# Attention stage: fp32 products of the outputs and fp32 transposes alternate with bf16 matmuls of V, K and Q

**Trace summary.** One profiled execution on the slowest core, in us unless ns is written; L12 is line 12 of the kernel. 1 busy time (PEld: TensorE's weight loads), 2 busy tenths in 40 slices (PEclk: granted clock), 3 DMA queues, 4 the chain that ended last, 5 costly groups with the idle time before them and its releaser, 6 DMA issues.

```text
span 2200.8 us, 33333 instructions; the slowest of 8 cores (2186.4 to 2200.8 us)
## 1 busy us (share of the span) xinstructions
PE 2154.7 (98%) x11729; PEld 1153.3 (52%) x11729; DVE 1063.8 (48%) x1688; ACT 533.6 (24%) x773; POOL 660.5 (30%) x426
## 2 busy tenths in 40 slices
PE   6999999999999999999999999999999999999998
PEld 4666766776676544444444444444444444444443
DVE  6745345445545626525455555534344444444435
ACT  4333234233333422211212121111111211111112
POOL 1135356455545734212222112120112222221113
PEclk9999999999999999999999999999999999999999
DMA  7258447456657994441423324233322444322153
GB/s 208 54 169 252 158 144 242 148 191 208 188 177 196 249 264 162 162 154 53 158 92 127 132 84 170 77 139 132 135 96 93 149 113 150 115 82 115 53 177 125
DMA packets 99842, 324.33 MB, mean 147 GB/s; under 512 B 9520, under 2 KB 16992, under 8 KB 98656
## 3 DMA queue, kind: packets, MB, share of 16 engines
q1 hardware_dynamic: 95072, 313.81, 45.0%
q10 hardware_dynamic: 4608, 8.39, 1.0%
HBM read 236.15 MB, written 86.01 MB: 146 GB/s over the span
## 4 chain that ended last, share of the span: by engine, by line
PE 93%; DMA 2%; DVE 2%; issue 1%; ACT 1%; DVEq 0%; SPq 0%; POOL 0%; ACTq 0%; POOLq 0%
PE PS L1406 28%; PE PS L1407 28%; PE PS L1408 28%; PE PS L1508 3%; PE PS L1515 2%; PE PS L1470 2%; DMA RW<-wv 1%; DMA RW<-fs 1%; PE PS L1492 1%; PE PS L1478 1%; PE PS L1580 1%; PE PS L1528 0%; DVE RH L873 0%; DMA RW<-x_in 0%; POOL RH L710 0%
## 5 line engine op out<-in xcount | busy, mean ns | idle before, releaser
L1406 PE MATMUL PS<-RW,RX 128*128 128x512 bf16 (+1 forms) x1536 | 532.1, 346 | 0.0
L1407 PE MATMUL PS<-RW,RX 128*128 128x512 bf16 (+1 forms) x1536 | 531.8, 346 | 0.0
L1408 PE MATMUL PS<-RW,RX 128*128 128x512 bf16 (+1 forms) x1536 | 531.5, 346 | 0.0
L1082 DVE TENSOR_TENSOR RX<-PS,RX 128x512 f32<-128x512 f32 x352 | 242.0, 690 | 356.9 <-PE PS L1408 355.6
L749 POOL TENSOR_TENSOR RW<-RW 128x512 bf16<-128x512 f32 x128 | 155.5, 1217 | 849.7 <-ACT RW L1378 849.7
L1406 PE MATMUL PS<-RH,RW 128*128 128x512 bf16 x896 | 339.8, 379 | 1.0 <-ACT RH L1249 1.0
L1408 PE MATMUL PS<-RH,RW 128*128 128x512 bf16 x896 | 339.8, 379 | 0.0
L1407 PE MATMUL PS<-RH,RW 128*128 128x512 bf16 x896 | 339.8, 379 | 0.0
L1372 ACT ACTIVATE RW<-RW,b1s 128x512 f32<-128x512 f32 x128 | 92.4, 722 | 937.4 <-DVE RW L1102 937.4
L1406 PE MATMUL PS<-RX,RW 128*128 128x512 bf16 x768 | 294.0, 383 | 3.6 <-DVE RX L844 3.3
L1407 PE MATMUL PS<-RX,RW 128*128 128x512 bf16 x768 | 293.9, 383 | 0.0
(11 more groups left out here) (125 smaller groups left out, 2130.3 us busy)
## 6 DMA issues: line engine op xcount, KB each, us to landing
RW<-w_sc SPq DMA_DIRECT2D x32, 1792.0 KB, 9.8
RX<-w_sc SPq DMA_DIRECT2D x32, 1024.0 KB, 5.4
RW<-fq SPq DMA_DIRECT2D x47, 512.0 KB, 8.8
RW<-fs SPq DMA_DIRECT2D x47, 512.0 KB, 10.2
w_sc<-RH SPq DMA_DIRECT2D x20, 896.0 KB, 5.3
w_sc<-RW SPq DMA_DIRECT2D x12, 896.0 KB, 5.3
w_sc<-RH SPq DMA_DIRECT2D x20, 512.0 KB, 5.0
RH<-fq SPq DMA_DIRECT2D x17, 512.0 KB, 7.0
```

Of the source, the lines that this page charges most:

```text
L1082: vector.tensor_tensor(z, src, z, ALU.add).then_inc(zev, 1)
L1406: tensor.matmul(out, lh, rh_, start=start, stop=False)
L1407: tensor.matmul(out, lh, rl, start=False, stop=False)
L1408: return tensor.matmul(out, ll, rh_, start=False, stop=stop)
```

**Timings so far.**

- time, median of 3 runs: 2207.51 us (2200.62 to 2652.25)
- span of the profiled execution, slowest core (core 2): 2200.8 us
- spans of the 8 cores: 2186.4 to 2200.8 us
- mean granted TensorE clock, by core: 0.990 to 0.993
- TensorE busy: 2154.7 us (98%)
- TensorE weight loads (overlap matmuls): 1153.3 us (52%)
- VectorE / ScalarE / GpSimd busy: 48% / 24% / 30%
- TensorE's share of the chain that ended last: 93%
- TensorE busy, 150 to 1000 us of the span: 835.78 of 850.00 us

**Computes.**

```python
xn = layernorm(x)
# recurrent layer: 16 heads of 64; q, k, v = xn @ Wq.T, xn @ Wk.T, xn @ Wv.T, by heads
qf, kf = softplus(q) + 1e-6, softplus(k) + 1e-6
# over time t, per head:
kv += outer(kf[t], v[t]);  z += kf[t]
out[t] = (qf[t] @ kv) / (qf[t] . z + 1e-6)
s = out @ Wo.T
# feed-forward: weights dequantized from int
h = layernorm(xn) * gamma + beta
g = silu(xn + 0.5 * (silu(h @ W1 + b1) @ W2 + b2))
result = x + s * g
```

**Change tried.** Single matmuls of a product can now be issued on their own (`mm1`, with `j` from 0 to 23 in place of halves). Each of the 16 output products is followed by one V matmul where the unit has a tile in its last place; in the other units (3, 11, 19, 27 to 31) six of K's matmuls stand between them, one after every second output product. Each of the eight transposes of a unit is followed by one Q matmul (after the last Q, by one of Wo; the four of `turn` in unit 31 stay as they were). `v_slots` gives the last place to units 4 to 10, 12 to 18 and 20 to 26, where before it was units 5 to 10, 13 to 18 and 21 to 26, and the first place also to units 11, 19 and 27. No product is added or removed. `proj_q`, `proj_k` and `wo_mm` are changed as `proj_v` is.

```diff
@@ v_slots
-        for u, places in enumerate([(0, 3), (0, 1, 3), (0, 1, 3), (0, 1, 3), (0, 1, 3), (0, 3)]):
+        for u, places in enumerate([(3,), (0, 3), (0, 3), (0, 3), (0, 3),
+                                    (0, 1, 3), (0, 1, 3), (0,)]):
             for i in places:
-                out[8 * g - 3 + u][i] = tiles.pop(0)
+                out[8 * g - 4 + u][i] = tiles.pop(0)
...
@@ TensorE: products
+            def mm1(i, out, lh, ll, rh_, rl, start, stop):
+
+                return tensor.matmul(out, ll if i == 2 else lh, rl if i == 1 else rh_,
+                                     start=start and i == 0, stop=stop and i == 2)
+
...
-            def proj_v(v, tt):
+            def proj_v(v, tt, j0=0, j1=24):
...
-                for kt in range(8):
-                    inst = mm3(bank(2, 0, 256), hi_t(XB, b, kt, 128 * tt, 128),
...
+                for j in range(j0, j1):
+                    kt = j // 3
+                    inst = mm1(j % 3, bank(2, 0, 256), hi_t(XB, b, kt, 128 * tt, 128),
...
-                if u >= 1:
+
+            def turn_k(u, c):
+                k = KB_O + 512 * (u % 2)
+                if c == 0 and u >= 1:
                     tensor.wait_ge(olo, u)
-                for c in range(4):
-                    inst = tensor.transpose(bank(5, 128 * c, 128), rh(k + 128 * c, 128), ident[:])
-                inst.then_inc(ktd, 1)
+                inst = tensor.transpose(bank(5, 128 * c, 128), rh(k + 128 * c, 128), ident[:])
+                if c == 3:
+                    inst.then_inc(ktd, 1)
...
-            def outputs(u):
+            def outputs(u, i):
+
+                c, h = divmod(i, 4)
                 p, b = divmod(u, 4)
-                tensor.wait_ge(sev, u + 1)
-                tensor.wait_ge(aev, 2 * u + 2)
+                if i == 0:
+                    tensor.wait_ge(sev, u + 1)
+                    tensor.wait_ge(aev, 2 * u + 2)
                 q = QB_O + 512 * (u % 2)
-                for c in range(4):
-                    first = b == 0 and c == 0
-                    for h in range(2):
-                        inst = tensor.matmul(
-                            bank(6 + h, 65 * c, 65), rh(AM_O + 512 * h + 128 * c, 128),
-                            rh(v_at(b, c) + 130 * (p % 2) + 65 * h, 65),
-                            start=True, stop=first)
-                    for h in range(2):
-                        r0, r1 = 64 * h, 64 * h + 64
-                        if not first:
-                            inst = tensor.matmul(
-                                bank(6 + h, 65 * c, 65),
-                                RH[r0:r1, q + 128 * c:q + 128 * c + 128],
-                                RH[r0:r1, st(4 * b + c):st(4 * b + c) + 65],
-                                start=False, stop=True)
-                        if c == 3:
-                            inst.then_inc(cd, 1)
-
-            def turn(u):
-                tensor.wait_ge(nev, u + 1)
-                if u < 2:
-                    tensor.wait_ge(xlo, 8 * (u + 2) + 6)
-                for c in range(4):
-                    inst = tensor.transpose(bank(5, 128 * c, 128), rw(NM_O + 128 * c, 128),
-                                            ident[:])
-                inst.then_inc(dd, 1)
-
-            def wo_mm(i, half):
+                first = b == 0 and c == 0
+                if h < 2:
+                    tensor.matmul(
+                        bank(6 + h, 65 * c, 65), rh(AM_O + 512 * h + 128 * c, 128),
+                        rh(v_at(b, c) + 130 * (p % 2) + 65 * h, 65),
+                        start=True, stop=first)
+                elif not first:
+                    r0, r1 = 64 * (h - 2), 64 * (h - 2) + 64
+                    inst = tensor.matmul(
+                        bank(4 + h, 65 * c, 65),
+                        RH[r0:r1, q + 128 * c:q + 128 * c + 128],
+                        RH[r0:r1, st(4 * b + c):st(4 * b + c) + 65],
+                        start=False, stop=True)
+                    if c == 3:
...
```

The order of issue on TensorE:

```diff
             turn_x(0, 0, 8)
-            for half in range(2):
-                proj_q(0, half)
-            for half in range(2):
-                proj_k(0, half)
+            proj_q(0, 0, 24)
+            proj_k(0, 0, 24)
             for tt in range(4):
                 proj_v(0, tt)
                 if tt < 3:
                     turn_x(1, *[(0, 2), (2, 5), (5, 8)][tt])
+
+            def next_q(u, j0, j1):
+
+                if u < NU:
+                    proj_q(u, j0, j1)
+                else:
+                    wo_mm(0, j0, j1)
+
+            def next_k(u, j0, j1):
+
+                if u < NU:
+                    proj_k(u, j0, j1)
+                else:
+                    wo_mm(1, j0, j1)
+
+            next_q(1, 0, 4)
             for u in range(NU):
                 nu = u + 1
-                if nu < NU:
-                    proj_q(nu, 0)
-                else:
-                    wo_mm(0, 0)
+                next_q(nu, 4, 12)
                 if 0 in VT[u]:
                     proj_v(*VT[u][0])
                 scores(u)
                 if 1 in VT[u]:
                     proj_v(*VT[u][1])
-                if nu < NU:
-                    proj_q(nu, 1)
-                else:
-                    wo_mm(0, 1)
+                for c in range(4):
+                    turn_k(u, c)
+                    next_q(nu, 12 + c, 13 + c)
+                next_q(nu, 16, 24)
                 state_steps(u)
-                if nu < NU:
-                    proj_k(nu, 0)
-                else:
-                    wo_mm(1, 0)
+                next_k(nu, 0, 12)
                 if u < 2:
                     turn_x(u + 2, 0, 2)
                 if 2 in VT[u]:
                     proj_v(*VT[u][2])
                 if u < 2:
                     turn_x(u + 2, 2, 4)
-                outputs(u)
                 if 3 in VT[u]:
-                    proj_v(*VT[u][3])
+                    for i in range(16):
+                        outputs(u, i)
+                        proj_v(*VT[u][3], i, i + 1)
+                    proj_v(*VT[u][3], 16, 24)
+                    k = 12
+                else:
+                    for i in range(16):
+                        outputs(u, i)
+                        if i % 2 == 1 and i < 12:
+                            next_k(nu, 12 + i // 2, 13 + i // 2)
+                    k = 18
                 if u < 2:
                     turn_x(u + 2, 4, 6)
-                    proj_k(nu, 1, 0)
+                    next_k(nu, k, 18)
                     turn_x(u + 2, 6, 8)
-                    proj_k(nu, 1, 1)
-                elif nu < NU:
-                    proj_k(nu, 1)
-                else:
-                    wo_mm(1, 1)
-                turn(u)
+                    k = 18
+                next_k(nu, k, 24)
+                for c in range(4):
+                    turn(u, c)
+                    if nu < NU:
+                        next_q(nu + 1, c, c + 1)
                 if u == 2:
                     tensor.wait_ge(rst, 4)
                     tensor.transpose(bank(6, 0, P)[0:48, :], SR[:], ident[:]).then_inc(rsd, 1)
             for i in range(2, 32):
-                for half in range(2):
-                    wo_mm(i, half)
+                wo_mm(i, 0, 24)
             def y_half(g, r):
```

More of the change, by code:

```diff
@@ L1408, in mm3, with proj_q @@
                 return tensor.matmul(out, ll, rh_, start=False, stop=stop)
-            def proj_q(u, half):
+            def mm1(i, out, lh, ll, rh_, rl, start, stop):
+                return tensor.matmul(out, ll if i == 2 else lh, rl if i == 1 else rh_,
+                                     start=start and i == 0, stop=stop and i == 2)
+            def proj_q(u, j0, j1):
                 p, b = divmod(u, 4)
-                if half == 0:
+                if j0 == 0:
                     tensor.wait_ge(wlo, CI["q", p, 0] + 1)
@@ L1417, in proj_q @@
                 w = 2 * (WQ_O + 1024 * (p % 2))
-                for kt in range(4 * half, 4 * half + 4):
-                    inst = mm3(bank(0), WB[:, w + 128 * kt:w + 128 * kt + 128],
+                for j in range(j0, j1):
+                    kt = j // 3
+                    inst = mm1(j % 3, bank(0), WB[:, w + 128 * kt:w + 128 * kt + 128],
                                WB[:, w + 1024 + 128 * kt:w + 1024 + 128 * kt + 128],
@@ L1422, in proj_q, with proj_k @@
                                start=(kt == 0), stop=(kt == 7))
-                if half == 1:
+                if j1 == 24:
                     inst.then_inc(qd, 1)
-            def proj_k(u, half, part=None):
+            def proj_k(u, j0, j1):
                 p, b = divmod(u, 4)
-                if half == 0:
+                if j0 == 0:
                     tensor.wait_ge(wlo, CI["k", p, 0] + 1)
@@ L1433, in proj_k @@
                 w = 2 * (WK_O + 1024 * (p % 2))
[L1434 to L1437, removed]
+                for j in range(j0, j1):
+                    kt = j // 3
```

(47 more changed lines are left out.)

**Predicted.** The prediction took TensorE to bound the attention stage. From about 2204 us before, +12 us for the outputs in units with V and -3 us for shorter waits for K gave 2212 us as stated, range 2178 to 2236.

**After the run.** Slower: a run takes 1.7% more time than it did.

The changed kernel takes 2242.1 us (2241.5 to 2242.67), against 2206.66 us before: a ratio of 1.017, 95% interval 1.0154 to 1.0186. It is slower by 35 us; forecast were 2212 us and a range up to 2236. In some executions the cores of one die show a lower granted clock and take longer (the 2652.25 us of before is one): medians and ranges have them in, ratios don't. (A profiled execution of its own took 2240.6 us on its slowest core, 39.8 us more than the 2200.8 of before.)

The account below looks back on a forecast made before the run.

Parts of the forecast that it names:

- TensorE bounds the stage, so only distances and waits count: Attention stage: TensorE busy 835.78 of 850 us, so order counts only by distances between instructions and waits.
- A switch from 128 to 64 rows isn't hidden, and V between the pair adds one: Output chunks with V: each 64-row product gets its own change of rows and loses 0.1 us or so.
- 128-row products gain 0.02 us each: Output chunks with V: 128-row fp32 products gain 0.02 us each when alternated with V's matmuls.
- The rival: Outputs: a bf16 matmul hides one 0.09 us load per fp32 product; 2165 us; chance of over 2% faster 0.09.
- The sum for the outputs: Outputs: about 0.12 us lost per chunk, four chunks, 24 units with V: +12 us; units with K about nothing.
- The waits for K fall by 3 us: Scores: three more units have a V tile ahead, 0.9 us less waiting each, -3 us from 9.8 us.
- Division still ends in time for the transposes: Between outputs and transposes: the division would still end in time; no time was added for it.
- The transposes bring next to nothing: Transposes alternated with Q: at 0.11 us for 128 columns they look bound by columns, so next to no gain.

**Why the prediction was wrong.**

The main cause, outright: the change puts a V matmul of 128 rows before, between and behind the two 64-row fp32 products of every chunk. A 64-row product and its V then take 0.36 + 0.21 us, where two 64-row products side by side took 0.37 us and a V 0.11. In 24 units that outweighs what the 128-row products won: at the full clock a block of outputs with its sixteen V grew from 5.49 to 6.88 us (from 4.98 to 5.95 in seven of the units), 30 us in all. The rest is mostly TensorE's longer wait for the next unit's K, 8 us. With the 64-row products left in pairs and everything else of the change kept, the kernel took 2201.5 us, no slower than the original; with those products made 128 rows deep in the changed order it took 2183.1 us, against 2242.1 for the change.

Point by point:

- **"TensorE bounds the stage, so only distances and waits count": right.** Busy time of the other engines hardly moved, and distances and waits give the loss.
- **"A switch from 128 to 64 rows isn't hidden, and V between the pair adds one": right in direction, far too small.** This is the larger of the two steps that failed. It gave 0.1 us of loss to a 64-row product and 12 us in all. A 64-row product with its V went from 0.29 us (half of 0.37, and 0.11) to 0.57: 0.28 us lost. The size was taken from one transition, the 0.20 us from a V matmul to the scores, which shows only the way in. The rest was missed: the way back (V behind a 64-row product takes 0.21 us and not 0.11), and the overlap of the pair. The overlap alone, tested in the original kernel by putting both products on the same rows, makes the pair 0.59 us long in place of 0.37: 0.22 us. Splitting the pair costs (0.57 x 2) - (0.37 + 0.32) = 0.45 us over keeping it; about half is that overlap and the other half, 0.23, by difference, the second change of tiles in and out. The shares are rough: with the state products made 128 rows deep a product and its V took 0.28 us in place of 0.57, which puts a change in and out at 0.29 and leaves 0.16 for the overlap. The Trainium skill, "TensorEngine Tiling (Array Packing)", Key Properties, says both: changing the tiling mode drains TensorE, and different tiles can load weights and multiply in parallel. The traces agree, with 0.21 for 0.11 us behind a 64-row product, and 0.59 for 0.37 us without parallel tiles.
- **"128-row products gain 0.02 us each": right for the products themselves.** With V a product took 0.28 us, against 0.30 (half of 0.39, and 0.11) in a unit's first chunk, where nothing of 64 rows stands ahead. In the other chunks it was 0.41 (half of 0.59, and 0.11), but those 0.10 us more are the change back from 64 rows, which the original pays inside its 0.59 and the new order pays in V. The average of 0.12 us per record that the forecast took for a load had these changes in it: in the first chunk a record took 0.39 / 4 = 0.10. The rival, that a bf16 matmul hides a load of 0.09 us in each fp32 product whatever its rows, came true for none of them: with every output product on 128 rows the kernel got faster because the changes of tiles were gone, not because V hid loads (0.28 us with V behind each, against 0.30 apart).
- **The sum for the outputs.** Forecast +12 us, measured +30. With this term alone put right the forecast would have been 2231 us, still inside its range; it took the next one as well to leave it. (The forecast's own sum, 2204 + 12 - 3, is 2213 and not 2212.)
- **"The waits for K fall by 3 us": wrong sign, the other step that failed.** They rose from 9.8 to 17.7 us, in fewer places. The forecast counted units with a V tile ahead of the scores and didn't look at what six K matmuls leave behind the outputs in the eight units without V: VectorE needs 7.3 us from the outputs' end to the new K. With K alone put behind the outputs again the wait was 8.3 us and the kernel took 2227.1 us, 15 us less, some of it by a slightly higher clock.
- **"Division still ends in time for the transposes": right.** They waited 2.5 us for it, against 3.4.
- **"The transposes bring next to nothing": right.** 0.11 us each, before and after, with Q's matmuls at 0.21 between them. The new deal of V, tried alone, gave a ratio of 1.0001.
- **Clock.** The sum left it out. It rose a little with the change, from a mean of 0.990 to 0.993 up to 0.992 to 0.995, which by estimate gives 4 us back (0.002 x 2240).

Together: +30 for V's units, -2 for K's six matmuls among the outputs (the outputs with those six took 4.71 us, against 3.63 + 6 x 0.215 = 4.92 one behind the other, in eight units), +8 for the wait for K, +4 for longer waits for x in the lead-in and the first units, -1 for the division, -4 for the clock: +35 us. The medians differ by 35.4 us, the two profiled executions by 39.8, so a few us stay open. Open too is why TensorE waits longer for x: V's new deal alone started the fourth unit no later, so it is the transposes alternated with Q or the Q matmuls drawn ahead, which weren't tried apart. With the outputs in a block again 30 us came back, but at a lower clock (0.985 on the slowest core, against 0.992), so that number understates what the order of the outputs and the wait cost.

**What to carry to other kernels.**

Before putting a matmul between others, look at how many rows each uses: here two 64-row products in different halves of the array were cheapest side by side, with everything of 128 rows before or behind the pair. Between 128-row fp32 products of few columns, bf16 matmuls did no harm (0.28 us for both, against 0.30 apart). When a price is read from one transition, read the one back too, and ask what stands behind a block on the other engines before taking TensorE's work away from behind it.

**What the runs showed of the hardware.**

- A change of tile size costs on both sides: in the changed kernel a 64-row fp32 product of 65 columns behind a 128-row bf16 matmul took 0.36 us and the bf16 matmul behind it 0.21, against 0.17 and 0.11 us when all use 128 rows.
- Making the contraction twice as deep made the kernel faster: 2183.1 us with all output products on 128 rows, against 2242.1 us with 64-row ones in the same order, and 2201.5 with 64-row pairs. That kernel also computed something else; filling the other 64 rows with zeros, which would keep the result, wasn't tried.
- TensorE's clock fell to its lower level (1.2 of 2.4 GHz) while the engine was never idle. With both 64-row products on the same rows the granted clock was 0.55 and 0.60 in two stretches of 4 us that were busy throughout, behind a stretch of fp32 products with few columns, and 1.00 before and after; the clock of the cores was 0.973 to 0.976 against 0.990 to 0.993, by estimate 39 of the 59 us that kernel lost.
- How the outputs are ordered moved the clock too. With all of them in one block and the rest of the change kept, it fell at 13 of the 32 blocks on the slowest core, 1.6 us for each (7.1 in place of 5.49 us); with bf16 matmuls between the products it fell at none. In the original order it fell at 5.
